# Score and maximum matmuls split over the four column tiles of TensorE in a chain of attention layers

### What does this kernel compute?

```python
# first block, x is (4, 1024, 128)
w = jnp.einsum('bshd,bzhd->bhsz', q, k)
w = w / jnp.sqrt(jnp.float32(DV))
w = jax.nn.softmax(w, axis=-1)
vw = jnp.einsum('bhsz,bzhd->bshd', w, v)
out = vw.reshape(b, s, NHEADS * DV) @ Wo.T + bo
...
# each of the six nodes
q = ew[c, 0] * (nodes[in_q] @ We[eq] + be[eq])
k = ew[c, 1] * (nodes[in_k] @ We[ek] + be[ek])
v = ew[c, 2] * (nodes[in_v] @ We[ev] + be[ev])
o = _mha(q, k, v, Wq[c], Wk[c], Wv[c], Wo[c])
nodes[c] = act_w[c] * o + q
...
x = x + _L0_attn_ref(_layernorm(x), ...)
x = x + _L0_ffn_ref(_layernorm(x), ...)
```

### Which lines change?

Each score matmul with 128 output partitions becomes four matmuls with 32 output partitions: 32 columns of the stationary operand each, the same moving operand of 512 columns, and the outputs in partitions 0, 32, 64 and 96 of the same buffer. Each of the two matmuls of a maximum tile is split in the same way. The contraction rows, the types, the waits and the semaphore increments (on the last matmul) stay. The matmuls with one load each for these two lines go from 4096 and 4096 to 16384 and 16384.

```diff
@@ def score
-                pe.matmul(sc[:, i % 3, :], k_aug[0:KM, g % 2, h, 128 * kc:128 * kc + 128],
-                          q_aug[0:KM, g % 2, h, 512 * qh:512 * qh + 512], start=True, stop=True).then_inc(s["scores_ready"], 1)
+                for c in range(4):
+                    last = pe.matmul(sc[32 * c:32 * c + 32, i % 3, :], k_aug[0:KM, g % 2, h, 128 * kc + 32 * c:128 * kc + 32 * c + 32],
+                                     q_aug[0:KM, g % 2, h, 512 * qh:512 * qh + 512], start=True, stop=True)
+                last.then_inc(s["scores_ready"], 1)
@@ def max_scores
                 for half in range(2):
-                    last = pe.matmul(region[:, half, :], q_aug[0:KR, par, h, 128 * qb:128 * qb + 128],
-                                     k_aug[0:KR, par, h, 512 * half:512 * half + 512], start=True, stop=True)
+                    for c in range(4):
+                        last = pe.matmul(region[32 * c:32 * c + 32, half, :], q_aug[0:KR, par, h, 128 * qb + 32 * c:128 * qb + 32 * c + 32],
+                                         k_aug[0:KR, par, h, 512 * half:512 * half + 512], start=True, stop=True)
                 last.then_inc(s["ring_full"], 1)
```

### Where does the old version spend its time?

The page is one execution under the profiler, slowest core; times in us unless marked ns, Lnnn a source line. Parts: engine busy times, 40 slices in busy tenths (PEclk is TensorE's granted clock), DMA queues, the critical chain, the costliest instruction groups (busy, mean ns, idle before and its releaser), DMA issues.

```text
span 3508.8 us, 59852 instructions
## 1 busy us (share of the span) xinstructions
PE 3331.0 (95%) x18157; PEld 1048.5 (30%) x18157; DVE 2749.8 (78%) x2714; ACT 2245.2 (64%) x4321; POOL 760.0 (22%) x618
## 2 busy tenths in 40 slices
PE   4899999999999999999999999999999999999984
PEld 3123323233233333333333333323333332333221
DVE  7888878878788887878788788878878787888842
ACT  0066666666666766666676666767666676766674
POOL 1212202122112122211212222121222212222110
PEclk7599999999999999999999999999999999999997
DMA  8523334343244444344444433444344344434201
GB/s 194 108 72 75 81 77 102 79 114 69 82 85 103 93 96 75 90 83 82 103 93 93 76 92 80 89 96 99 88 101 77 71 103 82 102 87 73 52 28 32
DMA packets 172234, 304.94 MB, mean 87 GB/s; under 512 B 36762, under 2 KB 67118, under 8 KB 171694
## 3 DMA queue, kind: packets, MB, share of 16 engines
q1 hardware_dynamic: 171886, 300.59, 39.6%
HBM read 203.99 MB, written 96.49 MB: 86 GB/s over the span
## 4 chain that ended last, share of the span: by engine, by line
PE 90%; DVE 5%; issue 3%; ACT 1%; DMA 1%; SPq 0%; ACTq 0%; DVEq 0%
PE acc L766 29%; PE sc L744 28%; PE ring L753 25%; PE ring L690 5%; DVE mx L1141 3%; PE ring L708 2%; PE ring L724 2%; ACT probs L842 1%; DMA xt<-rest_t 1%; DVE xhat L1105 0%; PE ring L734 0%; PE ring L716 0%; DMA res_sb<-resid 0%; ACT L849 0%; ACT L842 0%
## 5 line engine op out<-in xcount | busy, mean ns | idle before, releaser
L1141 DVE TENSOR_REDUCE mx<-ring 128x1 f32<-128x1024 f32 x2048 | 2430.3, 1219 | 539.2 <-PE ring L753 534.9
L842 ACT ACTIVATE probs<-sc 128x512 f32<-128x512 f32 x4096 | 2149.2, 601 | 1024.0 <-PE sc L744 1021.6
L744 PE MATMUL sc<-q_aug,k_aug 99*128 99x512 bf16 x4096 | 1248.0, 385 | 60.3 <-issue 37.6
L753 PE MATMUL ring<-k_aug,q_aug 96*128 96x512 bf16 x4096 | 1256.0, 388 | 35.0 <-DVE mx L1141 25.7
L766 PE MATMUL acc<-probs,v_sb 128*32 128x512 f32 x8192 | 1102.6, 611 | 0.7 <-ACT ctx_t L861 0.7
L744 PEld LDWEIGHTS sc<-q_aug,k_aug 99*128 99x128 bf16 x4096 | 316.0, 97 | 1330.7 <-ACT probs L842 1085.1
L753 PEld LDWEIGHTS ring<-k_aug,q_aug 96*128 96x128 bf16 x4096 | 393.2, 99 | 464.0 <-DVE mx L1141 102.4
L363 POOL CAST msp<-mx 128x32 bf16<-128x32 f32 x64 | 13.4, 209 | 1531.0 <-DVE mx L1141 1530.9
L902 POOL TENSOR_TENSOR ctx_t<-ctx_t,rden_b 128x2048 f32<-128x2048 f32 x32 | 145.0, 4532 | 747.3 <-DMA rden_b<-rdens 747.3
L766 PEld LDWEIGHTS acc<-probs,v_sb 128*32 128x32 f32 x8192 | 162.1, 108 | 434.2 <-ACT probs L842 316.3
L981 DVE TENSOR_SCALAR q<-ring,w_a 128x1024 f32<-128x1024 f32 x62 | 79.6, 1284 | 35.0 <-PE ring L690 35.0
(11 more groups left out here) (118 smaller groups left out, 955.5 us busy)
## 6 DMA issues: line engine op xcount, KB each, us to landing
k_aug<-parts_k SPq DMA_DIRECT2D x384, 128.0 KB, 6.5
q_aug<-parts_q SPq DMA_DIRECT2D x384, 128.0 KB, 7.1
parts_k<-ksp SPq DMA_DIRECT2D x32, 768.0 KB, 4.3
parts_q<-qsp SPq DMA_DIRECT2D x32, 768.0 KB, 3.6
resid<-q SPq DMA_DIRECT2D x32, 512.0 KB, 2.8
xv<-xt SPq DMA_DIRECT2D x32, 512.0 KB, 5.1
res_sb<-resid SPq DMA_DIRECT2D x32, 512.0 KB, 5.6
rden_b<-rdens SPq DMA_DIRECT2D x256, 64.0 KB, 2.3
```

What stands on the lines that cost most here:

```text
L744: pe.matmul(sc[:, i % 3, :], k_aug[0:KM, g % 2, h, 128 * kc:128 * kc + 128], q_aug[0:KM, g % 2, h, 512 * qh:512 * qh + 512], start=True, s ...
L753: last = pe.matmul(region[:, half, :], q_aug[0:KR, par, h, 128 * qb:128 * qb + 128], k_aug[0:KR, par, h, 512 * half:512 * half + 512], sta ...
L842: act.activation(probs[:, n % PRING, j, :], sc[:, i % 3, :], ACT.Exp).then_inc(s["exp_done"], 1)
L1141: dve.tensor_reduce(mx[:, u // 32, u % 32 // 4, u % 4:u % 4 + 1], region, AX.XY, ALU.max).then_inc(free, 1)
```

### What were the times without the change?

| | us | share of the span |
|---|---|---|
| median of 3 runs | 3506.85 (3502.83 to 3507.28) | |
| span of the profiled execution | 3508.8 | |
| PE busy | 3331.0, 18157 matmul records | 95% |
| PEld busy | 1048.5, 18157 records | 30% |
| DVE busy | 2749.8 | 78% |
| ACT busy | 2245.2 | 64% |
| POOL busy | 760.0 | 22% |
| share of PE in the chain that ended last | | 90% |

### What did the forecast say?

PE was taken to set the pace, at 2.83 us a slot without a chore. Seams removed, f32 chores, and fourth-score wait with stagger: -246 + 38 + 40, about -170 us, giving 3,335 us, 8 times in 10 between 3,265 and 3,410.

### What happened to the run time?

The kernel now needs 4.3% less time.

The changed kernel takes 3353.85 us (median of 4 runs, 3350.09 to 3361.59), the kernel before in the same comparison 3507.07 us: a ratio of 0.9565, 95% interval 0.955 to 0.9581, or 153 us less. The profiled execution went from a span of 3508.8 to 3348.3 us. The mean granted clock is 0.968 (0.965 before). The pages' rows of the granted clock in tenths, before and after, show two low slices at the start and one at the end, and 0.9 or more, not a constant 1.00, in between.

What follows compares the result with a forecast made beforehand.

Steps and rivals of the forecast that it cites:

- The seam, put at 0.24 us a slot: Value matmuls and the scores behind them: 0.13 us lost entering column tiles, 0.11 going back, in each of 1024 slots.
- No cost for f32 beside bf16 or for four tiles at once: At L716, behind the value matmuls: eight bf16 column-tile matmuls take 0.11 us, so neither type step nor four tiles costs anything.
- The added loads hide: Score and maximum matmuls: four loads of 32 columns need about 0.08 us of each 0.215 us stream, so should hide.
- The strongest way to a slower kernel: 64 score and maximum matmuls a slot at 0.25 us a stream add 0.28 us, ending near 3,590 us; slower overall 0.11.
- The wait of the fourth score for ACT and the stagger: Fourth score's load held until ACT frees a buffer, plus four-tile stagger: 0.03 to 0.05 us a slot, about 40 us.
- The f32 chores, put at 0.24 us each for two new seams: About 160 full-width f32 chores get a seam on both sides, giving back 160 x 0.24 = 38 us.
- Every slot gains, and VectorE follows a slot of 2.6 us: Seam saving counted in 1024 slots; DVE, needing 2.37 us a slot for two reductions, narrowly follows a 2.6 us slot.

### Why was the prediction right?

The prediction was 3,335 us (3,265 to 3,410), faster; measured were 3353.85 us against 3507.07, ratio 0.9565. The main cause of the gain is that a slot no longer changes the shape of TensorE's tiles twice. That is worth 0.22 us net in each of 797 plain slots: 2.83 to 2.61 us, -170 us. A slot is one round of four scores, two maximum tiles and the value matmuls; a plain one holds none of the chores (projections, transposes and mrow, the row maxima); a seam is a change of tile shape from one group of matmuls to the next.

**The seam, put at 0.24 us a slot: right, and shown.** Before, the value matmuls took 0.99 us behind full-width maxima and the scores behind them 0.54; after, 0.86 and 0.43. With the scores alone split, and so four changes of shape in a slot instead of two, the slot grew to 3.05 us and the kernel to 3710.3 us, slower than before by 5.9%, though half of the matmuls had the new form. With half of each slot split and still two changes, the median plain slot stayed at 2.83 us; that kernel took 3572.1 us all the same, through longer stalls at the turns of the loop and the time at half clock behind them (126 us at 0.50, against 75). With tiles of 64 outputs beside the values' 32, the 0.99 and the 0.55 came back and the kernel took 3590.99 us: what counts is one shape throughout, not column tiling as such. The Trainium skill, "TensorEngine Tiling (Array Packing)", Key Properties, says that a change of tiling mode, not of the tile alone, drains the TensorEngine. These rows agree and put the price at 0.11 to 0.13 us a change for the bf16 and value matmuls.

**No cost for f32 beside bf16 or for four tiles at once: right.** It was read from the eight mrow matmuls, bf16 in column tiles, that took 0.11 us behind the f32 value matmuls. After the change, eight tiled score matmuls of 512 columns take 0.43 us, as two full ones did.

**The added loads hide: right.** The loads of the score and maximum matmuls went from 8192 to 32768, and matmuls that follow their like still take 0.43 us for 512 columns twice. The strongest way to a slower kernel, 0.25 us a stream, did not come about: 0.43 for two streams is 0.215 each. (By the terms of the prediction's own sum, such a slot leads to about 3,624 us; its 3,590 leaves out the 40 us for the fourth score.)

**The wait of the fourth score for ACT and the stagger, put at 0.03 to 0.05 us a slot: right, at the lower end.** The pair with the fourth score takes 0.45 instead of 0.43, and the plain slot 2.61 instead of the 2.58 that eight streams of 0.215 and 0.86 for the values give.

**The f32 chores, put at 0.24 us each for two new seams: right in kind, too small.** The chore adds 2.01 us to a plain slot now (4.62 less 2.61), and added 1.72 before (4.55 less 2.83): 0.29 us. The larger part is on entry: the out chore takes 1.91 us where its streams take 1.72. The prediction's sum lets these slots gain 0.24 from their value matmuls and lose 0.24 at the chore; in fact the slots with k, q1, q, v or out lost 18 us in all, where the sum, with its 0.04 us for the fourth score, has 151 x 0.04 = 6 us. The seams are 11 of the 18 (0.07 us at the median of 151 slots). Most of the rest is a single slot of 12.1 us, in which TensorE waited 4.8 us for the DMA that loads the residual; before, such waits came to 0.3 us. With the f32 projections in column tiles as well, these slots fell to a median of about 4.4 us, which shows that most of the added 0.29 us is at the seams.

**Every slot gains, and VectorE follows a slot of 2.6 us: wrong in the mrow slots.** The step counted 1024 slots at 0.24 us. The 62 slots with the mrow chore kept their median of 3.06 us and gained 3.4 us in sum instead of about 12. What TensorE saved there it waited for VectorE: the mrow matmuls take one of the two regions that maximum tiles are written to, so the next maximum tile waits until VectorE's second reduction, of two that take 2.36 us, has ended. It starts 0.78 us behind the scores instead of 0.43; before, 0.54.

Predicted were -170 us, measured -153. The 12 us more that the f32 chore slots lost and the 9 us less that the mrow slots gained, against 11 us more in the plain slots (-170 for the sum's -159), give 10 of the 17 us that are missing; the two profiled executions differ by 160 us and the medians by 153, which is the other 7. That the total came so close is in part luck: these errors have both signs.

### What carries over to other kernels?

Where a stream of matmuls alternates between shapes of tile, count the changes of shape per iteration and price them from the chain of waits: a piece behind its like against a piece behind another shape. If one side must stay in small tiles, the other side gains by taking exactly that shape, even at the same streaming time and with four times the instructions. Do all of the alternating work or none of it: a half conversion can add seams and be slower than the start, as with the scores alone split (3710.3 us). Where a second engine is close behind, as VectorE with 2.37 us of reductions in a slot of 2.61, look for the slots in which it has less slack: there the gain is lost.

### What did the runs show of the hardware that was not expected?

Two column tilings of different width (64 and 32 outputs) are as far apart as full width and 32: the value matmuls took 0.99 us instead of 0.86 in both cases, and the scores behind them 0.55 and 0.54 instead of 0.43.

More instructions have a price that the typical slot doesn't show. With the f32 chores split as well, the median slots of a step sum to 93.5 us instead of 94.6, and the kernel is 26 us slower all the same, with stalls of some 1 to 3 us inside groups of matmuls. With half of each slot split the median did not move at all, and the kernel is about 69 us slower than before: TensorE stands still twice where the loop turns, and its clock is at half (0.50) for 7 to 10 us behind it. Medians of a slot and the time of the kernel can point in opposite directions; both have to be read.

Column tiles drift apart after such a stall. In the timeline of matmuls of the kernel with the f32 chores split as well (start us, us, engine, what), value matmuls begin before the last score and maximum matmuls that stand ahead of them in the program, each column tile going on in its own time:

```profile
1598.27 0.61 PE L761 MATMUL ring<-k_aug,q_aug 96*32 96x512 bf16 x6
1598.66 0.38 PE L750 MATMUL sc<-q_aug,k_aug 99*32 99x512 bf16 x1
1598.70 0.60 PE L774 MATMUL acc<-probs,v_sb 128*32 128x512 f32 x3
1598.88 0.38 PE L750 MATMUL sc<-q_aug,k_aug 99*32 99x512 bf16 x1
1599.09 0.38 PE L761 MATMUL ring<-k_aug,q_aug 96*32 96x512 bf16 x1
```

By 1601.68 the groups are whole again, eight at a time.
